# A graph attention sum: one chunk in four weighed on ScalarE, head by head, in place of VectorE

## The diff under test

For rows wider than 128 with more than one head (the first convolution alone), VectorE weighs chunks 0 to 2 of a quad, and ScalarE weighs chunk 3 with eight activations, one per head, scaled by that head's weight. In ScalarE's program `scale_heads(q)` stands ahead of `build_onehot(q + 4)`. TensorE waits for all eight (`scaled`) before it sums the quad.

```diff
     by_scalar = H == 1
+    by_vector = K - 1 if width > P and not by_scalar else K
...
+                def scale_heads(q):
+                    for k in range(by_vector, K):
+                        for h in range(H):
+                            mine = rows[:, q % RQ, k, h * (width // H):(h + 1) * (width // H)]
+                            nc.scalar.activation(mine, mine, ACT.Copy,
+                                                 scale=rows[:, q % RQ, k, width + h:width + h + 1]).then_inc(scaled, 1)
...
+                    act.wait_ge(weights_kept, k + 1)
                     for i in range(BQ):
                         beside_quad((k + 1) * BQ + i)
+                        scale_heads(k * BQ + i)
                         if k * BQ + ahead + i < quads:
                             build_onehot(k * BQ + ahead + i)
...
                     pe.wait_ge(ready, q + 1)
                     pe.wait_ge(weighed, q + 1)
+                    wait_after(pe, scaled, (q + 1) * (K - by_vector) * H)
...
-                    mine = rows[:, q % RQ, :, :]
+                    mine = rows[:, q % RQ, 0:by_vector, :]
                     per_head = mine[:, :, 0:width].rearrange("p k (h n) -> p k h n", h=H)
                     nc.vector.tensor_tensor(per_head, per_head, mine[:, :, width:width + H].unsqueeze(3)
-                                            .broadcast_to([P, K, H, width // H]), ALU.mult).then_inc(weighed, 1)
+                                            .broadcast_to([P, by_vector, H, width // H]), ALU.mult).then_inc(weighed, 1)
```

More of the change, by code:

```diff
@@ L2065, in fused_attention @@
         weights_kept, most_kept, has_kept = sem("weights_kept"), sem("most_kept"), sem("has_kept")
-        measured, ready, weighed, summed, added, zeroed = (
-            sem(n) for n in ("measured", "ready", "weighed", "summed", "added", "zeroed"))
+        measured, ready, weighed, scaled, summed, added, zeroed = (
+            sem(n) for n in ("measured", "ready", "weighed", "scaled", "summed", "added", "zeroed"))
         dve = sem("dve")
```

## The program it belongs to

```python
def _gat_conv(x, src, dst, W, a_src, a_dst, b, heads, out_c):
    n = x.shape[0]
    h = (x @ W).reshape(n, heads, out_c)
    s = jnp.einsum('nhc,hc->nh', h, a_src)
    d = jnp.einsum('nhc,hc->nh', h, a_dst)
    e = jax.nn.leaky_relu(s[src] + d[dst], NEG_SLOPE)
    e_max = jax.ops.segment_max(e, dst, num_segments=n)
    e = jnp.exp(e - e_max[dst])
    denom = jax.ops.segment_sum(e, dst, num_segments=n)
    alpha = e / (denom[dst] + 1e-16)
    msg = h[src] * alpha[:, :, None]
    out = jax.ops.segment_sum(msg, dst, num_segments=n)
    return out.reshape(n, heads * out_c) + b
...
h = _gat_conv(x, src, dst, W1, att_src1, att_dst1, b1, heads=8, out_c=32)
h = jax.nn.relu(h)
out = _gat_conv(h, src, dst, W2, att_src2, att_dst2, b2, heads=1, out_c=256)
```

## The kernel as it stood

| What | Value |
|---|---|
| Time, median of 3 runs | 4228.95 us (4226.34 to 4238.27) |
| Profiled execution | 4231.46 us, span 4229.6 us |
| Busy TensorE (matmul) / VectorE / ScalarE / GpSimd | 2609.3 / 2288.8 / 1210.3 / 1822.5 us |
| Mean granted TensorE clock | 0.777 of full speed |
| Sums of the first convolution lie in | about 400 to 965 us of the span |

### Its profile

One profiled execution on the slowest core, in us unless ns is written; L12 is line 12 of the kernel. 1 busy time (PEld: TensorE's weight loads), 2 busy tenths in 40 slices (PEclk: granted clock), 3 DMA queues, 4 the chain that ended last, 5 costly groups with the idle time before them and its releaser, 6 DMA issues. The chain is left out here.

```text
span 4229.6 us, 47660 instructions
## 1 busy us (share of the span) xinstructions
PE 2609.3 (62%) x11175; PEld 1657.1 (39%) x11176; DVE 2288.8 (54%) x5649; ACT 1210.3 (29%) x3120; POOL 1822.5 (43%) x1878
## 2 busy tenths in 40 slices
PE   0104666663355451677744975888873883599998
PEld 0003333332233341545442653333332563455555
DVE  5743777775344456333335136888877998511111
ACT  0003334331377672344431110000001441133233
POOL 1004777743677773355450001777762991100000
PEclk9997878786688786688855987555556997599999
DMA  1034444431455551411110002999993770200000
GB/s 44 8 68 116 126 127 127 127 76 36 131 131 133 134 122 36 70 24 24 24 27 1 1 26 93 342 345 346 349 314 101 218 219 21 61 0 0 0 0 30
DMA packets 353197, 441.61 MB, mean 104 GB/s; under 512 B 95856, under 2 KB 293810, under 8 KB 353034
## 3 DMA queue, kind: packets, MB, share of 16 engines
q0 software_dynamic: 82688, 223.62, 19.3%
q1 hardware_dynamic: 247050, 195.68, 15.9%
q10 hardware_dynamic: 23296, 20.46, 1.6%
HBM read 364.38 MB, written 75.22 MB: 104 GB/s over the span
## 5 line engine op out<-in xcount | busy, mean ns | idle before, releaser
L2087 POOL DMA_INDIRECT c_a_rows<-table,g_src_col x832 | 820.8, 986 | 431.5 <-issue 237.3
L2170 PE MATMUL c_a_psA<-c_a_rows,c_a_onehot 128*128 128x273 f32 (+1 forms) x1664 | 517.0, 451 | 195.0 <-issue 94.8
L1291 POOL DMA_INDIRECT r_a_rows<-table,r_a_slot x416 | 396.2, 952 | 557.6 <-DVE r_a_slot L1203 426.0
L2238 DVE TENSOR_TENSOR c_agg<-c_agg,c_a_psA 128x273 f32 (+1 forms) x832 | 358.8, 431 | 301.4 <-PE c_a_psA L2170 238.0
L2170 PEld LDWEIGHTS c_a_psA<-c_a_rows,c_a_onehot 128*128 128x128 f32 x1664 | 317.7, 212 | 323.8 <-issue 206.0
L1320 PE MATMUL r_a_psE<-r_query_parts,r_a_onehotT 128*128 x1248 | 341.8, 412 | 145.1 <-DVE r_store L1247 99.0
L2087 POOL DMA_INDIRECT t_a_rows<-table,g_src_col x272 | 256.9, 945 | 260.5 <-PE t_a_psA L2170 123.0
L2840 DVE SCALAR_TENSOR_TENSOR xs<-l_e_psY,l_gate,xs 128x256 f32 (+1 forms) x200 | 83.5, 477 | 437.1 <-PE l_e_psY L2802 437.1
L2105 ACT ACTIVATE c_a_onehot<-iota,g_lane_col 128x128 f32<-128x128 f32 x832 | 264.1, 388 | 195.3 <-PE c_a_psA L2170 187.7
L1617 POOL TENSOR_TENSOR r_c_rows<-r_c_rows,r_store 128x256 f32<-128x256 f32 x312 | 232.2, 773 | 107.6 <-DMA r_c_rows<-spill 106.0
L2823 ACT ACTIVATE l_e_hidden<-l_e_psH,l_bias,l_scale 128x512 f32<-128x512 f32 (+1 forms) x224 | 162.5, 731 | 377.6 <-PE l_e_psH L2790 377.3
(11 more groups left out here) (577 smaller groups left out, 4588.3 us busy)
## 6 DMA issues: line engine op xcount, KB each, us to landing
spill<-r_a_rows SPq DMA_DIRECT2D x104, 512.0 KB
r_c_rows<-spill SPq DMA_DIRECT2D x104, 512.0 KB, 4.8
c_a_lanes<-g_lane_rows SPq DMA_DIRECT2D x208, 128.0 KB, 3.4
c_a_rows<-table,g_src_col POOLq DMA_INDIRECT x832, 2.9
r_a_lanes<-g_lane_rows ACTq DMA_DIRECT2D x104, 128.0 KB
t_a_lanes<-g_lane_rows SPq DMA_DIRECT2D x68, 128.0 KB, 2.9
r_a_kinds<-g_type_rows ACTq DMA_DIRECT2D x104, 64.0 KB
r_a_rows<-table,r_a_slot POOLq DMA_INDIRECT x416
```

The source lines that it names most:

```text
L1291: nc.gpsimd.indirect_dma_start(out=rows[:, b, k, :], out_offset=None, in_=table[:, :], in_offset=bass.IndirectOffsetOnAxis(ap=slot[:, b, k ...
L2087: nc.gpsimd.indirect_dma_start(out=rows[:, q % RQ, k, 0:width + H], out_offset=None, in_=table[:, :], in_offset=bass.IndirectOffsetOnAxis( ...
L2170: nc.tensor.matmul(psA[:, n % BANKS, 0:RW], onehot[:, q % RING, k, :], rows[:, q % RQ, k, :], start=True, stop=True).then_inc(summed, 1)
L2238: nc.vector.tensor_tensor(place, place, psA[:, n % BANKS, 0:RW], ALU.add).then_inc(added, 1)
```

## Forecast, written ahead of the run

GpSimd's gathers and VectorE-paced sums bound the first convolution before; a closed chain would make blocks 51.6 us against 29.3 us, 290 us over 13 blocks, less about 13 us: some 275 us slower, 4500 us, range 4430 to 4600.

## On the chip

The kernel now needs 8.8% more time.

The changed kernel took 4600.9 us (median of 4 runs, 4598.45 to 4604.44) against 4229.23 us before: a ratio of 1.0876, 95% interval 1.0857 to 1.0894. It is 372 us slower, 0.9 us above the top of the range.

The account below looks back on a forecast made before the run.

Parts of the forecast that it names:

- The main cause: First convolution: ScalarE's order makes build, scaling and sums one chain per quad, 6.8 us a quad against about 3.7 us.
- The scaling: ScalarE, chunk 3 of each quad: eight activations of 128x32 at 0.21 us, 1.7 us in all.
- The build and the signals: Each quad's chain: ScalarE's one-hot build takes about 2.0 us (1.28 + 0.63), signals between engines 0.2 us.
- The sums: TensorE's sums of each quad in the chain: 2.6 us or up to 4.0 us, taken as 2.9 us.
- the upper case: Sums of a quad taking up to 4.0 us, as in the block's first quad before the change.
- The sum: First convolution: 22 us more a block, 290 us over 13 blocks, about 13 us back, some 275 us slower.
- The way to the other side: ScalarE's scaling runs under the previous quad's sums; VectorE's 32 us comes off, 4198 us; faster by over 0.3%: chance 0.03.
- The prediction's own first point: First convolution: GpSimd gathers almost without a pause, 1.34 us a chunk, 43 us for a block of 32.

## Afterwards

### Why the prediction was right on the cause and short on the size

**The main cause.** The kernel is 372 us slower because ScalarE's program puts the scaling of quad q+1 behind the building of the one-hot of quad q+4, and that build waits for the sums of quad q, while the sums of quad q+1 wait for the scaling. Build, scaling and sums, which overlapped before, then run in series, 7.8 us a quad on average in place of about 3.7 us. The prediction said so from the code and the trace before. It is shown twice: with the same scaling one quad earlier in ScalarE's program the kernel took 4221.0 us, and with the order left alone and two more one-hot buffers, so that the build needn't wait for the quad in hand, it took 4223.2 us. Both have all of the work that the change gave to ScalarE, and the whole loss is gone.

**The scaling.** Taken as eight activations at 0.21 us, 1.7 us; measured 1.79 us for the eight. This held. The Trainium skill, in "ScalarE: Activation LUTs", § What ACT_TABLE_LOAD costs, gives 186 ns + 0.833 ns a column, 93 ns more for a pointer operand, and an overlap of 93 ns between activations back to back. By it one of 32 columns with a pointer scale takes 306 ns and eight take 8 x 213 + 93 = 1.80 us, an estimate with which this trace agrees (306 ns, 1.79 us).

**The build and the signals.** 2.0 + 0.2 us were taken; the step measured 7.90 us, and without its scaling (1.79 us) and sums (3.98 us) 2.13 us are left. This held too.

**The sums: the step that failed.** They were taken at 2.9 us, close to the 2.6 us of the middle of a block before, with 4.0 us only as the upper case. They measured 4.0 us in most quads, 3.84 us on average (399.6 us busy for 104 quads). The prediction left the clock as it was, though in its own chain TensorE stands idle through build and scaling. TensorE waits 3.8 us in each step, and its granted clock in the stage was 0.61 in place of 0.80; in a quad whose sums took 3.98 us it was 0.50, the half level (1.2 GHz). The first quad of a block before, whose 3.98 us the prediction took as the upper case, had run at 0.50 too, behind the weights, in which TensorE had little to do; the later ones, at full clock, took about 2.6 us. So the row for the longer sums was there, and in the new chain most quads are like that first one. With eight spare matmuls put into that wait, the chain still closed, the clock was 0.89, the sums took 2.08 us and the kernel 4429.6 us (one run): the clock is worth at least 171 us of the loss. The Trainium skill, in "TensorE: Matmul & The Clock Gate", § HAM oscillation — how this bites in real kernels, describes matmul bursts that each start at the lower clock because of the waits between them; this trace agrees for most quads: 65 of the 91 that TensorE's timeline lists whole took 3.93 to 3.98 us, and the shortest 3.46 us.

**The sum.** From the weighing that opens a block to the last add, a block took 60.1 us on average in the profile after and 30.4 us in the one before: 387 us more in 13 blocks, where 290 us were forecast. The stretches between the blocks became 17 us shorter, where 13 us were forecast; VectorE's wait for gathered rows fell from 39.3 to 20.7 us. 387 - 17 is the 370 us between the two last adds. The excess over the forecast is mostly that of the sums: 3.84 us a quad in place of 2.9 us is 98 us over 104 quads. The last three steps of the convolution, behind the last build, took about 3 us each and gave back some 14 us; the smaller terms were not taken apart. For this reason the time, 4600.9 us, lies 0.9 us above the range of 4430 to 4600 us. The prediction had priced steps of 8 us at 390 us more, which is 4619 us, and yet ended its range below that.

**The way to the other side.** The prediction priced an open chain, with the scaling under the sums of the quad before, at 4198 us, all of VectorE's 32 us as gain. The two kernels that open it, by the earlier scaling and by the two more buffers, took 4221 and 4223 us. The relief alone, with no one scaling the fourth chunk, took 4225.8 us (ratio 1.0003): VectorE saved 29 us and waited 23 us more for gathered rows. The prediction's own first point, that GpSimd gathers almost without a pause at 43 us a block, was the right one, and the alternative forgot it.

### What to carry to other kernels

When work moves to another engine, look first at where it stands in that engine's program: an instruction that nothing delays waits all the same behind one that does, and if what it feeds releases that wait, the stages run in series. Put such work ahead of the wait, or give the waiting step more buffers; 1.8 us of scaling a quad then cost nothing. Where a chain idles TensorE, as here, price the sums at the lower clock as well (3.98 in place of 2.08 us a quad), and before hoping for relief on one engine, ask which other one (here GpSimd's gathers) already runs without a pause.

### What the runs showed of the hardware

More work made TensorE's part faster: eight spare matmuls a quad, put where TensorE waited, raised the granted clock from 0.61 to 0.89 and halved the sums from 3.98 to 2.08 us.

The kernel with the scaling one quad earlier was faster than the kernel before (ratio 0.9980, 0.9970 to 0.9989), though VectorE's relief alone gained nothing (1.0003). Whether the gathers are the reason isn't shown: they took 1018 ns on average there and 1033 ns with the relief alone, but each mean is from one profiled execution, of 4212.81 and of 4228.15 us.

With the relief alone, a gather took 0.95 us as a rule. Of the 56 gathers that began while VectorE was weighing, 54 took 1.22 to 1.66 us, and none of the others took over 1.02 us. One of the 54 starts at 625.25 us inside a pair of weighings that ends at 626.91 us (timelines of GpSimd and of VectorE); why it is longer was not tried:

```profile
624.00 0.94 POOL L2088 DMA_INDIRECT c_a_rows<-table,g_src_col  x1 [0.30 <-issue]
625.25 1.60 POOL L2088 DMA_INDIRECT c_a_rows<-table,g_src_col  x1 [0.30 <-issue]
```

```profile
625.08 1.83 DVE L2237 TENSOR_TENSOR c_a_rows<-c_a_rows 128x768 f32<-128x768 f32 x2 [1.27 <-ACT c_a_rows L2143]
```
